# A vision tower with routed experts on one core: new engine orders between embedding and experts

## What was changed

The order of calls on all engines is new between the embedding and the experts. GpSimd takes low parts 0 to 51 before the routing results, VectorE takes 52 to 63 one by one within the expert steps, and none is left to GpSimd there. ScalarE's function tables are loaded by tiny activations ahead of their use. VectorE, not GpSimd, subtracts the two top logits (`gap_of_top`), and `queries` is split off `front`. The blank rows of `slot_x` are built whole in SBUF and written by one contiguous DMA, with no second DMA of single words. Several `keep_busy` counts are new.

```diff
-    VEC_PIECES = (32, 33, 34, 35, 44, 45, 46, 47, 48, 49, 50, 51, 60, 61, 62, 63)
+    VEC_PIECES = tuple(range(52, 64))
+    VEC_STEPS = (3, 5, 6, 8, 9, 11, 12, 14, 15, 16, 17, 18)
     def on_pool(n):
         return n not in VEC_PIECES
...
         PRB = HB * HA * TOK
         probs = flat[:, (E - 1) * EW:(E - 1) * EW + 2 * PRB].rearrange("p (i b a t) -> p i b a t", i=2, b=HB, a=HA)
+        blanks = flat[:, EARLY * EW - MORE * ROW:EARLY * EW].rearrange("p (k w) -> p k w", k=MORE)
         csum = h1[:, 0, :]
         c1_row = h1[ONE_Q:TOKX, 1, :]
         pick_one = yy[ONE_Q:TOKX, 0, 0, 0:TOK]
         yc = reuse_shared(YB * D).rearrange("p (j d) -> p j d", j=YB)
         slot1 = sb("slot1", [P, CHUNK])
         own1 = sb("own1", [P, 1])
+        eighth = sb("eighth", [P, 1])
+        spare_no = sb("spare_no", [P, MORE], i32)
+        preload = sb("preload", [P, 1])
         PARTS = 2 * D
...
             sp.dma_start(wcomb[:, :], w_comb).then_inc(consts_in, 16)
             sp.dma_start(rt1[:, :], router[0:P, :]).then_inc(consts_in, 16)
             sp.dma_start(rt2[:, :], router[P:D, :]).then_inc(consts_in, 16)
-            load_pieces(0, STAGES)
-            sp.wait_ge(pool_consts, 1)
-            slots = slot_x.rearrange("(c p) w -> p c w", p=CHUNK)[:, E:CHUNKS, :]
-            sp.dma_start(slots[:, :, 0:ROW], spread(blank[:, :].rearrange("p (o w) -> p o w", o=1), 1, MORE)).then_inc(blank_out, 16)
-            sp.dma_start(out[NTOK:NTOK + SPARE, :], blank[0:SPARE, 0:D]).then_inc(blank_out, 16)
-            load_pieces(STAGES, 2 * STAGES)
-            sp.wait_ge(blank_out, 32)
-            sp.dma_start(slots[:, :, ROW - 2:ROW - 1].bitcast(i32), spare_row[:, :].rearrange("p (c o) -> p c o", o=1),
-                         allow_slow_non_contiguous=True).then_inc(blank_out, 16)
-            load_pieces(2 * STAGES, 50)
+            load_pieces(0, 2 * STAGES + 2)
+            sp.wait_ge(blank_ready, 1)
+            sp.dma_start(slot_x[E * CHUNK:CHUNKS * CHUNK, :].rearrange("(p k) w -> p k w", k=MORE), blanks).then_inc(blank_out, 16)
+            sp.dma_start(out[NTOK:NTOK + SPARE, :], blanks[0:SPARE, 0, 0:D]).then_inc(blank_out, 16)
+            load_pieces(2 * STAGES + 2, 52)
             sp.wait_ge(h1_kept, len(GROUPS))
             for a, n, rows in ((0, TILES - 1, TOK), (TILES - 1, 1, LAST)):
                 sp.dma_start(out[a * TOK:a * TOK + n * rows, :].rearrange("(t p) d -> p t d", p=rows),
                              h1[0:rows, a:a + n, :]).then_inc(out_base, 16)
-            load_pieces(50, NP * E)
+            load_pieces(52, NP * E)
...
             g.memset(halfpi[:, :], math.pi / 2)
             g.memset(mean_k[:, :], 1.0 / KD)
             g.memset(ones[:, :], 1.0)
-            g.memset(blank[:, :], 0.0)
             g.memset(ones_b[:, :], 1.0)
             g.memset(cum[:, :, :], 0.0)
...
             g.iota(c_iota_i[:, :, :], pattern=[[1, MORE], [0, E]], base=0, channel_multiplier=0)
             g.iota(home_i[:, :], pattern=[[CHUNK, E]], base=0, channel_multiplier=0)
             g.iota(away_i[:, :], pattern=[[-CHUNK, E]], base=(E - 1) * CHUNK, channel_multiplier=0)
-            g.iota(spare_row[:, :], pattern=[[0, MORE]], base=NTOK, channel_multiplier=1).then_inc(pool_consts, 1)
+            g.iota(spare_no[:, :], pattern=[[1, MORE]], base=NTOK, channel_multiplier=MORE).then_inc(pool_consts, 1)
             pool.wait_ge(pool_consts, 1)
             g.tensor_copy(c_iota[:, :, :], c_iota_i[:, :, :])
...
                                 ALU.subtract).then_inc(parts_ready, 1)
             square_adds(0)
-            rests(0, 13)
+            g.memset(blanks[:, :, :], 0.0)
+            pool.wait_ge(pool_iota, 1)
+            link(g.tensor_scalar(eighth[:, :], validi[:, 0:1], MORE / CHUNK, 0.5 * MORE / CHUNK - 0.5, ALU.mult, ALU.add))
+            link(g.tensor_scalar(eighth[:, :], eighth[:, :], MAGIC, None, ALU.add))
+            link(g.tensor_scalar(eighth[:, :], eighth[:, :], MAGIC, -float(CHUNK), ALU.subtract, ALU.mult))
+            g.tensor_scalar(blanks[:, :, ROW - 2].bitcast(i32), spare_no[:, :], eighth[:, 0:1], None, ALU.add).then_inc(blank_ready, 1)
+            rests(0, 9)
             square_adds(3)
             for t in range(TILES):
                 for k in range(2):
                     g.iota(xs[:, t, k, ROW - 2:ROW - 1].bitcast(i32), pattern=[[0, 1]], base=t * TOK, channel_multiplier=1)
-            rests(13, 40)
+            rests(9, 46)
             low_parts(0)
-            rests(40, 41)
+            rests(46, 48)
             low_parts(1)
-            rests(41, 44)
-            pool.wait_ge(hot_ready, len(GROUPS))
-            g.tensor_tensor(gap[0:TOK, :], top[0:TOK, :, 1], top[0:TOK, :, 0], ALU.subtract).then_inc(gap_ready, 1)
+            rests(48, POOL_FIRST)
             pool.wait_ge(place_ready, 1)
             g.tensor_tensor(meta[0:TOK, :, :, 0], spread(row_no[0:TOK, :].rearrange("p (t o) -> p t o", o=1), 2, E),
...
                     out=out, out_offset=bass.IndirectOffsetOnAxis(ap=rows, axis=0),
                     in_=yc[:, c % YB, :], in_offset=None, compute_op=ALU.add).then_inc(y_out[c % YB], 16)
-            pool.wait_ge(blank_out, 48)
+            pool.wait_ge(blank_out, 32)
             pool.wait_ge(xs_ready, len(GROUPS))
             pool.wait_ge(out_base, 32)
+            scatter_rows(0, 5)
             add_out(0)
-            rests(52, 54)
-            scatter_rows(0, 2)
-            add_out(1)
-            rests(54, 56)
-            scatter_rows(2, 4)
-            add_out(2)
-            rests(56, 58)
-            scatter_rows(4, 7)
-            rests(58, 60)
-            add_out(3)
-            scatter_rows(7, 10)
-            add_out(4)
-            for c in range(5, CHUNKS):
+            scatter_rows(5, 10)
+            for c in range(1, CHUNKS):
                 add_out(c)
         @block.scalar
...
                     if n == NP * 2:
                         sc.wait_ge(csum_ready, 1)
+                    if n == NP * (EARLY - 1):
+                        sc.wait_ge(blank_out, 32)
                     if n == NP * EARLY:
                         sc.wait_ge(tok_done, TILES)
                         sc.wait_ge(ssq_done, TILES)
-                        sc.wait_ge(blank_out, 48)
                         sc.wait_ge(vec_consts, 1)
                     sc.wait_ge(stage_in[n % STAGES], 16 * (n // STAGES + 1))
                     a.copy(hi_w[:, to:to + PW], stage[:, n % STAGES, :]).then_inc(hi_done, 1)
...
                 if t >= GN:
                     sc.wait_ge(scores_done, t - GN + 1)
                 a.copy(qT[:, t % GN], pcol(TURN_BANK[t], 0, HA * TOK).rearrange("p (a t) -> p a t", a=HA)).then_inc(qT_ready, 1)
+            def load_table(kind):
+                a.activation(preload[:, :], halfpi[:, :], kind)
             def attend(t):
                 sc.wait_ge(scores_done, t + 1)
...
             load_x(2)
             for j in range(NG):
                 squares(1, j, j + 1)
-                if j >= 3:
+                if 3 <= j <= 5:
                     high_parts(j - 3, j - 2)
-            high_parts(5, 7)
+            high_parts(3, 4)
             sc.wait_ge(tok_done, 2)
             a.copy(c1_row, ps[ONE_Q:TOKX, emb_at(0):emb_at(0) + D]).then_inc(c1_ready, 1)
             load_x(3)
+            high_parts(4, 5)
             for j in range(NG):
                 squares(2, j, j + 1)
-                if j in (3, 5, 7):
-                    high_parts(7 + j // 2 - 1, 7 + j // 2)
+                if j in (3, 6):
+                    high_parts(4 + j // 3, 5 + j // 3)
             theta_angle = [ps[0:TOK, 4 * BANK + i * Q:4 * BANK + (i + 1) * Q] for i in range(2)]
             cosine(0, ctheta[0:TOK, :], theta_angle[1], theta_angle[0])
-            high_parts(10, 13)
-            squares(3, 0, 3)
-            load_x(4)
+            high_parts(7, 10)
+            for j in range(NG):
+                squares(3, j, j + 1)
+                if j >= 2:
+                    high_parts(8 + j, 9 + j)
+                if j == 6:
+                    load_x(4)
+            high_parts(16, 20)
+            squares(4, 0, 3)
+            high_parts(20, 22)
+            cosine_of(0)
             for j in range(3, NG):
-                squares(3, j, j + 1)
-                high_parts(10 + j, 11 + j)
-            squares(4, 0, 3)
-            high_parts(18, 20)
-            cosine_of(0)
-            squares(4, 3, NG)
-            high_parts(20, 26)
+                squares(4, j, j + 1)
+                high_parts(19 + j, 20 + j)
+            load_table(ACT.Exp)
+            high_parts(27, 30)
             turned(0)
             turned(1)
             turned(2)
-            high_parts(26, 27)
+            high_parts(30, 31)
             attend(0)
-            high_parts(27, 29)
+            high_parts(31, 33)
+            attend(1)
             weighed_out(0)
-            attend(1)
-            high_parts(29, 31)
+            high_parts(33, 34)
+            attend(2)
```

(112 more changed lines are left out.)

## What the kernel has to compute

```python
h = layernorm(einsum(layernorm(patches), W_proj) + b_proj)    # 576 tokens, 4096 -> 192
xs = layernorm(h)[..., :96]
q = cos(xs) * cos(theta)                                      # 12 heads of 8, 9 tokens per image
h = h + softmax(q @ q.T / sqrt(8)) @ q @ W_combine.T
xf = layernorm(h)
top_w, top_idx = softmax_of_top_2(xf @ router_w.T)            # 8 experts
for e in range(8):                                            # hidden width 768
    out += (silu(xf @ Wg[e].T) * (xf @ Wu[e].T)) @ Wd[e].T * w_e
return h + out
```

## The kernel as it stood

| what | before |
|---|---|
| median of three runs | 242.29 us |
| profiled execution | 243.7 us, span 241.9 us |
| TensorE (PE) busy | 201.7 us (83%) |
| VectorE (DVE) busy | 144.2 us (60%) |
| ScalarE (ACT) busy | 126.5 us (52%) |
| GpSimd (POOL) busy | 136.9 us (57%) |
| low parts on GpSimd, L408 | 48 of 1.27 us mean, 43.3 us idle before them |
| low parts on VectorE, L408 | 16 of 1.16 us mean |

### Its profile

One profiled execution on the slowest core, in us unless ns is written; L12 is line 12 of the kernel. 1 busy time (PEld: TensorE's weight loads), 2 busy tenths in 40 slices (PEclk: granted clock), 3 DMA queues, 4 the chain that ended last, 5 costly groups with the idle time before them and its releaser, 6 DMA issues.

```text
span 241.9 us, 4779 instructions
## 1 busy us (share of the span) xinstructions
PE 201.7 (83%) x1576; PEld 152.6 (63%) x1576; DVE 144.2 (60%) x421; ACT 126.5 (52%) x288; POOL 136.9 (57%) x183
## 2 busy tenths in 40 slices
PE   0798999699997879558949997977879999999960
PEld 0798989699994546245524774744556767766740
DVE  3899957399559521668234768747963554455430
ACT  0524665769579757508825665445453444444430
POOL 7796554399999701002972888888852223332222
PEclk9999999979999999957897999999999999999995
DMA  6999999993278720420653422655243112222221
GB/s 206 424 426 289 415 322 401 305 373 130 59 226 244 199 83 3 133 80 12 180 157 104 120 57 59 148 190 175 39 103 78 18 19 39 41 38 41 19 30 17
DMA packets 19089, 36.29 MB, mean 150 GB/s; under 512 B 3674, under 2 KB 9082, under 8 KB 18554
## 3 DMA queue, kind: packets, MB, share of 16 engines
q1 hardware_dynamic: 15689, 27.43, 36.3%
q0 software_dynamic: 2944, 2.76, 7.7%
q10 hardware_dynamic: 432, 5.80, 5.8%
HBM read 31.63 MB, written 4.36 MB: 149 GB/s over the span
## 4 chain that ended last, share of the span: by engine, by line
PE 40%; POOL 13%; SPq 12%; DMA 10%; ACT 9%; DVE 7%; issue 6%; POOLq 1%; ACTq 0%
DMA stage<-w_exp 9%; POOL experts L408 8%; SPq L422 4%; PE ps L1428 4%; PE ps L1440 4%; PE ps L1429 4%; PE ps L1433 4%; PE ps L1432 4%; PE ps L1430 4%; POOL experts L507 3%; SPq L442 3%; DVE experts L408 3%; PE ps L1454 3%; PE ps L1455 3%; PE ps L1456 3%
## 5 line engine op out<-in xcount | busy, mean ns | idle before, releaser
L408 POOL TENSOR_TENSOR experts<-stage,experts 128x528 bf16<-128x528 f32 x48 | 58.0, 1274 | 43.3 <-ACT experts L667 43.2
L1209 PE MATMUL ps<-experts 128*117 128x193 f32 (+1 forms) x320 | 57.5, 341 | 8.8 <-DVE experts L914 7.7
L1209 PEld LDWEIGHTS ps<-experts 128*117 128x117 f32 (+1 forms) x320 | 55.4, 189 | 9.6 <-issue 8.0
L1139 DVE TENSOR_TENSOR shared<-shared,ps 128x256 f32<-128x256 f32 x48 | 20.1, 419 | 46.4 <-ACT shared L815 46.3
L667 ACT CAST experts<-stage 128x528 f16<-128x528 f32 x64 | 38.4, 632 | 12.0 <-DMA stage<-w_exp 11.9
L815 ACT ACTIVATE shared<-ps 128x256 f32<-128x256 f32 x48 | 18.5, 385 | 33.4 <-PE ps L1433 33.4
L651 ACT ACTIVATE experts<-experts 128x468 f32<-128x468 f32 x40 | 22.7, 590 | 17.8 <-POOL experts L507 8.6
L612 POOL DMA_INDIRECT out<-shared x8 | 12.4, 1545 | 29.7 <-ACT shared L840 27.0
L1454 PE MATMUL ps<-experts,shared 128*128 128x192 f16 (+1 forms) x96 | 23.7, 246 | 1.6 <-DVE shared L1144 1.6
L408 DVE TENSOR_TENSOR experts<-stage,experts 128x528 bf16<-128x528 f32 x16 | 18.5, 1159 | 8.7 <-ACT experts L667 8.6
L1440 PEld LDWEIGHTS ps<-ident,shared 128*128 128x128 f32 x96 | 12.8, 141 | 17.2 <-DVE shared L1139 9.7
(11 more groups left out here) (223 smaller groups left out, 357.6 us busy)
## 6 DMA issues: line engine op xcount, KB each, us to landing
stage<-w_exp SPq DMA_DIRECT2D x64, 264.0 KB, 3.2
experts<-x_t ACTq DMA_DIRECT2D x3, 1888.0 KB, 10.2
experts<-w_proj SPq DMA_DIRECT2D x4, 768.0 KB, 7.5
experts<-x_t SPq DMA_DIRECT2D x4, 472.0 KB, 8.2
experts<-x_t SPq DMA_DIRECT2D x1, 1888.0 KB, 14.8
slot_x<-experts SPq DMA_DIRECT2D x1, 1032.0 KB, 15.3
shared<-slot_x SPq DMA_DIRECT2D x8, 129.0 KB, 2.4
out<-h SPq DMA_DIRECT2D x1, 351.0 KB
```

Of the source, the lines that this page charges most:

```text
L408: ops.tensor_tensor(lo_w[:, to + EW:to + EW + PW], stage[:, n % STAGES, :], hi_w[:, to:to + PW], ALU.subtract).then_inc(split_pool if on_p ...
L1209: last = mm(dst, xbuf[:, t % 2, k, 0:m], gw[:, k, :], start=k == 0, stop=k == KT - 1)
```

## Forecast, written ahead of the run

Between attention and experts no engine is full; calls behind others in their own engine's list set the span. Terms 6.0 + 2.9 + 3.5 + 2 - 3 + 5.5 = 16.9 us take 242.3 to 225.4 us, range 217 to 234.

## Timing with the edit

Change in run time: -6.9%.

The changed kernel takes 226.05 us as the median of four runs (225.36 to 227.35) against 242.47 us before: a ratio of 0.931, 95% interval 0.924 to 0.939, or 16.4 us less. The profiled executions have spans of 241.9 and 223.5 us. In them the first expert matmul moves from 127.56 us to 119.11, and the time from it to the end of the span shrinks from 114.3 to 104.4 us. So about half of the gain lies ahead of the experts and half from their first matmul on. The two spans differ by 18.4 us, 2.0 us more than the medians do, and it is these 18.4 us that the two shares add up to.

The account below looks back on a forecast made before the run.

Parts of the forecast that it names:

- The layernorm of group 0: VectorE between attention and experts: layernorm no longer waits for low parts 32 and 33, taking away up to 6.0 us.
- The subtraction of the logits: ScalarE before gexp: subtraction on VectorE, not GpSimd behind three low parts, saves some 3.5 of 4.5 us waiting.
- Fewer idle matmuls ahead of group 1's transposes: TensorE before group 1's transposes: two of ten idle matmuls (3.58 us) are left, so about 2.9 us go.
- Tables and the order of attention: Ahead of the experts: earlier tables and tighter order of attention give about 2 us more, without a row.
- GpSimd's twelve more low parts ahead of the experts: GpSimd before the experts: 13.9 us of added low parts, mostly in time it now waits; charged 3 us.
- The expert steps: Within the steps: no low parts on GpSimd ends VectorE's slow ones and TensorE's gate waits, together about 5.5 us gained.
- The way to the other side: GpSimd's 13.9 us delays the first chunk, VectorE's twelve parts add up to 8.5 us: near 248 us; slower 0.05.

## Looking back

### Why the prediction was right in its time and wrong in its parts

The forecast was 225.4 us with a range of 217 to 234, and 226.05 us were measured. The direction and the size hold, and so do the two orders on VectorE and GpSimd ahead of the experts and the low parts within the steps as places of the gain. But that the sum is so near is luck, because two errors met: ahead of the experts 11.4 us were forecast and the first expert matmul came 8.5 us earlier; within the steps 5.5 us were forecast and the stretch from that matmul to the end shrank by 9.9 us (both from profiled executions, whose spans differ by 18.4 us where the medians differ by 16.4).

**The main cause** is a set of calls that stood behind others for no need. (A low part is the subtraction that frees the load buffer of a piece of expert weights.) Two of them, put right alone in the kernel before, give 9.4 us: the layernorm of group 0 behind low parts 32 and 33 on VectorE, and the subtraction of the logits behind three low parts on GpSimd (242.00 to 232.60 us). The other part is the dealing out of low parts within the steps: given back to GpSimd and VectorE as before, in a kernel otherwise changed, it costs 4.5 us (226.05 to 230.58 us). Some 2.5 us of the 16.4 are left, which no run ties to a single part of the change.

**The layernorm of group 0: forecast 6.0 us, right.** It started 5.9 us behind its projection, as VectorE did two low parts first, and starts 0.1 us behind it now. That edit alone took the kernel before from 242.66 to 236.26 us, 6.4 us less.

**The subtraction of the logits: forecast 3.5 us, nearly right.** ScalarE could not start the exponential of the logits' difference until GpSimd had done three low parts. Moved to VectorE alone, the subtraction gave 3.0 us (239.69 us), and with the layernorm's edit the gains add to 9.4 us, so they lie one behind the other on one path. Part of the 3.0 us falls within the steps: without the long wait ahead of it, the first expert matmul ran at full clock.

**Fewer idle matmuls ahead of group 1's transposes: forecast 2.9 us, wrong.** Ten matmuls that only keep TensorE busy stood there, and two are left. Group 1's logits followed group 0's by 6.30 us in the kernel before. With the edits of the layernorm and of the subtraction alone, and the ten matmuls kept, they followed by 4.77 us (105.94 to 110.71); in the changed kernel with two matmuls they follow by 4.75 us (107.10 to 111.85). The step that failed took the length of the ten matmuls, 3.58 us at a lowered clock, as what bounds this place. At full clock they take 2.33 us, and meanwhile ScalarE does five high parts of 2.77 us ahead of the copy that group 1's routing needs. So the wait only changes its owner: in the changed kernel TensorE stands 1.9 us there for that copy.

**Tables and the order of attention: forecast 2 us of gain, an estimate without a row, wrong in sign.** The projection of group 0 ends 1.9 us later than before. The lines that show why, from the timeline of the changed kernel (L665 high parts, L973 the new halving of tile 4's sums, L1251 TensorE's sums of it, L1273 scores):

```profile
58.20 0.63 ACT L665 CAST experts<-stage 128x528 f16<-128x528 f32 x1 [6.67 <-DMA stage<-w_exp]
...
71.23 0.90 DVE L973 TENSOR_TENSOR experts<-experts 128x234 f32<-128x234 f32 x1
72.18 0.95 PE L1251 MATMUL ps<-mean_k,experts 128*117 128x1 f32 x4 [4.77 <-DVE experts L973]
...
75.34 1.39 PE L1273 MATMUL ps<-shared 8*117 8x117 f32 x24
```

GpSimd does nine low parts, not thirteen, ahead of its sums of tile 3, so the load of piece 16 finds no buffer until they are done; ScalarE stands 6.7 us in front of that piece and 1.9 us more in front of the next three, and the squares of tile 4 stand behind them. TensorE has finished the embedding at 67.4 us, about 3 us earlier than before, but must wait 4.8 us for tile 4's sums. After this idle time its granted clock falls: it is 0.50 over the whole of 80 to 90 us, the level of 1.2 GHz, where it was 1.00, 2.4 GHz, before, and 24 matmuls of scores take 1.39 us instead of about 0.8. Moving six of the high parts behind the squares shifted the gap but did not remove it: TensorE then stood 6.4 us for ScalarE's copies of the queries, the clock was again 0.50 from 80 to 90 us, and the kernel took 224.67 us. What the low clock alone costs is therefore not separated; two groups of executions of that one kernel, 223.0 to 223.6 us and 225.8 to 226.2 us, at mean clocks of 0.952 to 0.967 and of 0.934, differ by about 2.5 us. The early load of the table for silu gave nothing that shows: in the kernel with the two edits alone that table is loaded at 117.14 us, as its first expert matmul starts, and the first ten steps take as long as in the changed kernel, to 0.01 us. The other tables, and the blank rows (their DMA landed in 5.1 us instead of 15.3), were not tested alone.

**GpSimd's twelve more low parts ahead of the experts: charged 3 us.** The last link to chunk 0 is now GpSimd's low part of the rows, for which TensorE stands 0.9 us. All parts of the change beyond the two edits cost 1.9 us in sum at the first expert matmul (119.11 against 117.26 us with the two alone), where this charge, the idle matmuls and the tables were together forecast to gain 1.9 us. What GpSimd's low parts and the clock each have of it is not told apart.

**The expert steps: forecast 5.5 us, too small.** The mechanism held. A low part on VectorE that met two on GpSimd took up to 3.65 us instead of 0.70 and ended about 0.6 us after them, and eight added subtractions on GpSimd, for which nothing waited, stretched the three low parts that met them to 0.95, 1.26 and 1.79 us. This is in line with what the Trainium skill states in "SBUF — State Buffer", section "Who interferes with whom": a VectorE instruction with two inputs in SBUF contends with a GpSimd instruction that reads SBUF. The trace agrees, and `gate`, which has one of its inputs in PSUM, takes 0.42 us in the mean before and after. In the kernel before, it kept its 0.42 us within a pair of low parts on GpSimd from 154.98 to 157.92 us.

The size was off because the forecast read only one such meeting, worth 2.9 us, and guessed the others, and because two other terms were not in it. The starts of the 48 steps, counted from 0, in the two traces show where the 9.9 us lie. Between the starts of steps 10 and 21 the kernel before takes 33.0 us and the changed one 23.7; TensorE's idle time falls by 7.5 us there. Of these 9.3 us, 6.0 stand behind VectorE's work that met a pair on GpSimd: three low parts and once `pick`, a comparison that also has both inputs in SBUF and took 2.6 us instead of 0.8. Another 1.3 us stand behind a load whose buffer such a low part had freed late, 1.8 us behind low part 63, which was ready just before its chunk, and 0.2 us are not assigned. Next, the first steps took 1.3 us more before: behind 3.7 us of idle time the first five expert matmuls ran at a granted clock of 0.50 and took 2.09 us, and 1.08 us after the change. Against this, the changed kernel loses 0.6 us where a late chunk's rows come late. With the low parts put back, the same steps 10 to 21 take 6.3 us more than in the changed kernel and not 9.3, so that 3 us of these waits go with other parts of the change; with which, no run shows.

The way to the other side, GpSimd and VectorE lengthening the path by their added low parts, did not come: VectorE's twelve took 0.70 to 0.74 us each, and no matmul in the steps waited for VectorE's gate.

### What to carry to other kernels

Where no engine is full, read for each late start which call its engine did just before, and what that call waited for: one line moved past another gave 6.4 us of 242 here. Small work that can go anywhere is best dealt out so that VectorE and GpSimd don't do its form with two SBUF inputs at once (0.70 us became up to 3.65 here), and early enough that the buffer it frees is loaded before the next engine in line asks for it. When orders are changed around a matmul stretch, look for a new gap on TensorE too, since what follows it may run at the lower clock, as it did here behind 4.8 us.

### What was not expected

TensorE's gap of 4.8 us behind an embedding that had become faster, and the clock of 0.50 after it, were not seen ahead. Nor was it that two GpSimd subtractions in a row, of which the second did not wait for the first, held VectorE's low part until both were done (3.30 us, ending 0.58 us behind the pair), while in two pairs where the second waits for the first by a semaphore it ended before the second had (1.26 us beside a pair of 2.83 us, and 1.79 beside 2.82). And the additions to the output leave little room now: in the run with eight extra subtractions GpSimd came to them later, and in its one trace (236.4 us; its four executions took 230.5 to 238.7) TensorE stood 8.1 us for the rows of a late chunk, where it waits 0.3 us for them in the changed kernel.
